# The GRU's old-slot gate products from fp16 parts, z made by ScalarE, first loads and all engine orders rearranged

**Trace summary.** How to read it: one execution, slowest core, us unless ns; L and a number is a source line. 1 busy time by engine, 2 the same in 40 slices (tenths; PEclk the granted TensorE clock), 3 DMA queues, 4 the chain that set the end, 5 groups by cost and what they waited for, 6 DMA issues and landing times.

```text
span 121.1 us, 5554 instructions; the slowest of 8 cores (118.5 to 121.1 us)
## 1 busy us (share of the span) xinstructions
PE 98.7 (81%) x1884; PEld 90.3 (75%) x1884; DVE 98.1 (81%) x311; ACT 84.5 (70%) x221; POOL 69.6 (57%) x107
## 2 busy tenths in 40 slices
PE   0043280998799999999999999999897996999991
PEld 0023070787579999999999999998896986999991
DVE  1338889897998888788888999888987568999792
ACT  3025937979999897855869565798873688777930
POOL 5200209397995849897887978798894702005000
PEclk9999999999999999999999999999999589999999
DMA  2699999995000000000000000000000000000000
GB/s 48 133 305 327 307 231 337 417 330 235 0 5 0 5 5 5 0 8 5 0 8 0 5 0 5 8 3 5 3 5 0 5 3 0 8 0 5 19 0 19
DMA packets 2266, 8.50 MB, mean 70 GB/s; under 512 B 384, under 2 KB 960, under 8 KB 1728
## 3 DMA queue, kind: packets, MB, share of 16 engines
q1 hardware_dynamic: 1952, 7.96, 20.9%
q10 hardware_dynamic: 288, 0.20, 0.8%
HBM read 8.05 MB, written 0.11 MB: 67 GB/s over the span
## 4 chain that ended last, share of the span: by engine, by line
PE 58%; issue 12%; POOL 9%; DMA 8%; DVE 5%; ACT 5%; SPq 1%; DVEq 0%; POOLq 0%; ACTq 0%
PE unit_ps L454 9%; PE score_ps L349 8%; DMA ctx_raw<-ctx 8%; PE score_ps L439 7%; PE unit_ps L403 5%; PE unit_ps L368 5%; PE unit_ps L286 5%; PE unit_ps L380 5%; POOL attn L1030 3%; PE unit_ps L392 2%; PE score_ps L357 2%; PE unit_ps L329 2%; PE unit_ps L385 2%; PE unit_ps L395 2%; ACT ctx_cols L687 2%
## 5 line engine op out<-in xcount | busy, mean ns | idle before, releaser
L1030 POOL TENSOR_TENSOR attn<-soft,attn 125x336 f16<-125x336 f32 x24 | 20.4, 856 | 2.8 <-ACT attn L731 2.6
L349 PE MATMUL score_ps<-qk,ctx_cols 128*128 128x56 f16 x432 | 15.0, 189 | 0.9 <-ACT ctx_cols L687 0.7
L349 PEld LDWEIGHTS score_ps<-qk,ctx_cols 128*128 128x128 f16 x432 | 13.8, 98 | 2.3 <-issue 2.2
L994 POOL TENSOR_TENSOR ctx_raw<-ctx_raw,ctx_rstd 128x768 f32<-128x768 f32 x6 | 11.7, 1958 | 5.4 <-DVE ctx_rstd L1159 5.4
L454 PE MATMUL unit_ps<-w_t,hidden 128*128 128x128 f16 x192 | 12.3, 219 | 1.3 <-DVE hidden L1301 1.2
L1220 DVE SCALAR_TENSOR_TENSOR soft<-score_ps,rden 125x336 f32<-125x336 f32 x24 | 12.1, 502 | 0.8 <-DVE rden L1214 0.7
L1210 DVE TENSOR_REDUCE den<-score_ps 125x6 f32<-125x336 f32 x24 | 11.8, 497 | 0.9 <-ACT score_ps L726 0.7
L439 PE MATMUL score_ps<-ycols,w_t 128*128 128x112 f16 x192 | 12.4, 228 | 0.1
L1036 POOL TENSOR_TENSOR w_t<-w_raw,w_t 128x512 f16<-128x512 f32 x10 | 11.6, 1157 | 1.5
L454 PEld LDWEIGHTS unit_ps<-w_t,hidden 128*128 128x128 f16 x192 | 11.0, 98 | 1.8 <-issue 1.5
L286 PE MATMUL unit_ps<-ident,ctx_rows 128*128 128x128 f16 x96 | 9.2, 250 | 3.9 <-ACT ctx_cols L687 3.3
(11 more groups left out here) (136 smaller groups left out, 264.2 us busy)
## 6 DMA issues: line engine op xcount, KB each, us to landing
w_raw<-w1t SPq DMA_DIRECT2D x2, 1024.0 KB, 16.4
w_raw<-w2t SPq DMA_DIRECT2D x2, 1024.0 KB, 20.7
ctx_raw<-ctx SPq DMA_DIRECT2D x2, 768.0 KB, 11.2
ctx_raw<-ctx SPq DMA_DIRECT2D x2, 384.0 KB, 7.1
ctx_raw<-ctx SPq DMA_DIRECT2D x1, 672.0 KB
gru_sb<-gru_wt SPq DMA_DIRECT2D x1, 384.0 KB, 10.4
qkv_sb<-wqkv ACTq DMA_DIRECT2D x1, 192.0 KB, 6.8
x_in<-x SPq DMA_DIRECT2D x1, 112.0 KB, 2.7
```

The costliest lines, as they stand in the source:

```text
L349: mm = pe.matmul(score_ps[:, 2 * (s % 2) + half, c * SLOTS:(c + 1) * SLOTS], ctx_cols[:, 2 * b + half, cp, c, :], qk[:, qp, b, :], start=( ...
L994: nc.gpsimd.tensor_tensor(rows, rows, ctx_rstd[:, j].unsqueeze(2).to_broadcast([128, HALF, D]), ALU.mult).then_inc(scaled_by_pool, 1)
L1030: nc.gpsimd.tensor_tensor(attn[0:TP, s % ARING, LO, chunks_of(half)], soft[0:TP, s % SRING, chunks_of(half)], attn[0:TP, s % ARING, HI, ch ...
```

**Starting point.**

| | us |
|---|---|
| time, median of 3 runs (122.95 to 123.6) | 123.02 |
| the profiled execution's own time | 122.77 |
| its span on the slowest core (cores 118.5 to 121.1) | 121.1 |
| busy: PE, DVE, ACT, POOL | 98.7, 98.1, 84.5, 69.6 |

**Computes.**

```python
# x (32, 56, 128), ctx (32, 1500, 128), all fp32; _layernorm as usual
k_proj, v_proj = rmsnorm(ctx, w) @ Wk.T, rmsnorm(ctx, w) @ Wv.T
for _ in range(3):                                   # slots starts as layernorm(x)
    q_proj = rmsnorm(slots, slot_norm_w) @ Wq.T
    scores = einsum('bkd,bmd->bkm', q_proj, k_proj) * SCALE
    attn = softmax(scores, axis=-2)                  # over the 56 slots
    attn = attn / (sum(attn, axis=-1) + EPS)
    updates = einsum('bkm,bmd->bkd', attn, v_proj)
    # GRU: gx from updates, gh from the old slots
    gx, gh = updates @ wih.T + bih, slots @ whh.T + bhh
    r, z = sigmoid(xr + hr), sigmoid(xz + hz)
    n = tanh(xn + r * hn)
    slots = (1 - z) * n + z * slots
x = x + slots
# then x = x + FFN(layernorm(x)): 8 experts, top 2, each gelu(x @ w1.T) @ w2.T, 128 -> 512 -> 128
```

**Change tried.** The old slots h and their gate weights are each split into two fp16 parts, and `gates_of_slots` makes 9 fp16 matmuls of 56 columns in place of 3 fp32 ones. The weights, and those of `value_gate_product`, are scaled by 64, which the following functions take back in their scale. ScalarE casts the high parts (`slot_weights_hi`, `first_h_hi`, `h_hi`), VectorE makes the weights' low part and GpSimd the slots' low part. z = 0.5 * z_tanh + 0.5 moves from GpSimd to ScalarE. x is issued on ScalarE's queue, the first context half first on SyncE's, and wqkv third on SyncE's. The call lists of TensorE, ScalarE, GpSimd and VectorE are rearranged throughout, of which the start of TensorE's is shown here. `value_gate_product` comes before the context's second transpose, the first two `gates_of_slots` directly after the first scores.

```diff
-            sp.dma_start(x_in[:], rows_of(x)).then_inc(x_loaded, DMA)
             load_ctx(0, slice(0, HALF), ctx_loaded[0])
             load_ctx(0, slice(HALF, CHUNKS), ctx_loaded[1])
+            sp.dma_start(qkv_sb[:].rearrange("p k d -> p (k d)"), wqkv).then_inc(qkv_loaded, DMA)
...
+                pe.wait_ge(h16_ready, s + 1)
+                if s == 0:
+                    pe.wait_ge(wh_ready, 1)
                 for k, (part, cols) in enumerate(((0, GATE_R), (1, GATE_Z), (2, GATE_HN))):
-                    mm = pe.matmul(bank_of(s)[:, cols], wh_t[:, part * D:(part + 1) * D], h[:, s % NB, :],
-                                   start=(k == 0), stop=False, skip_group_check=True)
+                    for n, (wp, hp) in enumerate(PRODUCTS):
+                        mm = pe.matmul(bank_of(s)[:, cols], wh16[:, wp, part * D:(part + 1) * D], h16[:, hp, s % NB, :],
+                                       start=(k == 0 and n == 0), stop=False, skip_group_check=True)
                 mm.then_inc(ghn_mm, 1)
 
...
             query_key_product()
             first_queries()
+            turn_ctx(0, HI)
             spread_first_rstd()
-            turn_ctx(0, HI)
+            value_gate_product()
             turn_ctx(0, LO)
             turn_ctx(1, HI)
             turn_ctx(1, LO)
             turn_ctx(2, HI)
-            value_gate_product()
             scores(0, 0)
+            gates_of_slots(0)
+            gates_of_slots(1)
             turn_ctx(2, LO)
...
+            def slot_weights_hi():
+                act.wait_ge(gru_loaded, DMA)
+                nc.scalar.mul(wh16[:, HI, :], wh_t[:, :], GATE_UP).then_inc(wh_hi_ready, 1)
+
+            def first_h_hi():
+                act.wait_ge(first_h_ready, NB)
+                nc.scalar.copy(h16[:, HI], h[:, :, :]).then_inc(h16_hi_ready, NB)
+
+            def h_hi(s):
+                act.wait_ge(h_ready, s - NB + 1)
+                wait_reuse(act, ghn_mm, s - NB + 1)
+                nc.scalar.copy(h16[:, HI, s % NB, :], h[:, s % NB, :]).then_inc(h16_hi_ready, 1)
+
...
                 nc.scalar.activation(z_tanh[:, s % 2, :], bank_of(s)[:, GATE_Z], ACT.Tanh,
-                                     bias=half_rz[:, 1:2], scale=0.5).then_inc(gates_tanh, 1)
+                                     bias=half_rz[:, 1:2], scale=0.5 / GATE_UP).then_inc(gates_tanh, 1)
                 nc.scalar.activation(bank_of(s)[:, GATE_R], bank_of(s)[:, GATE_R], ACT.Tanh,
-                                     bias=half_rz[:, 0:1], scale=0.5).then_inc(gates_tanh, 1)
+                                     bias=half_rz[:, 0:1], scale=0.5 / GATE_UP).then_inc(gates_tanh, 1)
+
+            def z_of_tanh(s):
+                act.wait_ge(gates_tanh, 2 * s + 1)
+                wait_reuse(act, cand_scaled, s - 1)
+                wait_reuse(act, zh_ready, s - 1)
+                nc.scalar.activation(z_gate[:, s % 2, :], z_tanh[:, s % 2, :], ACT.Copy, bias=0.5, scale=0.5).then_inc(z_ready, 1)
 
             def candidate(s):
                 act.wait_ge(npre_ready, s + 1)
                 cand = bank_of(s)[:, GATE_XN]
-                nc.scalar.activation(cand, cand, ACT.Tanh, bias=vec[:, BIH_N:BIH_N + 1])\
+                nc.scalar.activation(cand, cand, ACT.Tanh, bias=vec[:, BIH_N:BIH_N + 1], scale=1.0 / GATE_UP)\
                     .then_inc(cand_ready, 1)
 
...
+            act.dma_start(x_in[:], rows_of(x)).then_inc(x_loaded, DMA)
             act.dma_start(small_sb[:], small).then_inc(small_loaded, DMA)
-            act.dma_start(qkv_sb[:].rearrange("p k d -> p (k d)"), wqkv).then_inc(qkv_loaded, DMA)
...
+            def first_h_lo():
+                pool.wait_ge(h16_hi_ready, NB)
+                nc.gpsimd.tensor_tensor(h16[:, LO], h[:, :, :], h16[:, HI], ALU.subtract).then_inc(h16_ready, NB)
+
+            def h_lo(s):
+                pool.wait_ge(h16_hi_ready, s + 1)
+                nc.gpsimd.tensor_tensor(h16[:, LO, s % NB, :], h[:, s % NB, :], h16[:, HI, s % NB, :], ALU.subtract)\
+                    .then_inc(h16_ready, 1)
+
...
             def keep_slots(s):
 
-                pool.wait_ge(gates_tanh, 2 * s + 1)
-                wait_reuse(pool, cand_scaled, s - 1)
-                nc.gpsimd.tensor_scalar(z_gate[:, s % 2, :], z_tanh[:, s % 2, :], 0.5, 0.5, ALU.mult, ALU.add)\
-                    .then_inc(z_ready, 1)
                 pool.wait_ge(z_ready, s + 1)
                 wait_reuse(pool, h_ready, s - 1)
...
+            def slot_weights_lo():
+                dve.wait_ge(wh_hi_ready, 1)
+                nc.vector.scalar_tensor_tensor(out=wh16[:, LO, :], in0=wh_t[:, :], scalar=GATE_UP,
+                                               in1=wh16[:, HI, :], op0=ALU.mult, op1=ALU.subtract).then_inc(wh_ready, 1)
+
```

More of the change, by code:

```diff
@@ L485, in _ @@
             scores(2, 0)
+            shift(1, 1)
+            update_hi(0, 0)
             turn_ctx(5, LO)
             turn_ctx(6, HI)
-            update_hi(0, 0)
             update_hi(0, 1)
-            shift(1, 1)
+            shift(2, 0)
+            update_lo(0, 0)
+            update_lo(0, 1)
             scores(2, 1)
             turn_ctx(6, LO)
[L493 to L498, removed]
             update_hi(1, 0)
-            turn_ctx(7, LO)
+            update_hi(1, 1)
             gates_of_updates(0)
[L502 to L506, removed]
             update_lo(1, 0)
             update_lo(1, 1)
+            shift(2, 1)
+            turn_ctx(7, HI)
+            turn_ctx(7, LO)
+            scores(3, 0)
+            gates_of_updates(1)
+            gates_of_slots(2)
+            shift(3, 0)
+            gates_of_slots(3)
+            scores(3, 1)
             queries(4)
-            shift(3, 1)
             update_hi(2, 0)
-            gates_of_updates(1)
-            spread_rstd(4)
             update_lo(2, 0)
@@ L555, in _ @@
             scores(7, 1)
+            shift(7, 0)
             gates_of_updates(5)
+            spread_rstd(8)
             gates_of_slots(7)
-            shift(7, 0)
-            spread_rstd(8)
+            shift(7, 1)
             update_hi(6, 0)
@@ L569, in _ @@
             gates_of_updates(6)
+            gates_of_slots(8)
+            shift(8, 1)
+            spread_rstd(9)
             update_hi(7, 0)
-            spread_rstd(9)
-            gates_of_slots(8)
+            update_lo(7, 0)
             update_hi(7, 1)
-            shift(8, 1)
-            update_lo(7, 0)
             update_lo(7, 1)
             scores(9, 0)
+            scores(9, 1)
             queries(10)
-            scores(9, 1)
             gates_of_updates(7)
+            gates_of_slots(9)
             shift(9, 0)
@@ L588, in _ @@
             update_lo(8, 1)
+            scores(10, 0)
             queries(11)
-            scores(10, 0)
             scores(10, 1)
-            gates_of_updates(8)
-            spread_rstd(11)
             shift(10, 0)
             update_hi(9, 0)
+            spread_rstd(11)
+            gates_of_updates(8)
+            shift(10, 1)
+            update_lo(9, 0)
             update_hi(9, 1)
-            update_lo(9, 0)
+            scores(11, 0)
             update_lo(9, 1)
-            scores(11, 0)
             scores(11, 1)
-            shift(10, 1)
             shift(11, 0)
+            gates_of_slots(10)
+            shift(11, 1)
             gates_of_updates(9)
-            shift(11, 1)
-            gates_of_slots(10)
             gates_of_slots(11)
@@ L818, in _ @@
             attn_hi(0, 1)
+            weights_hi(1)
             copy_turned(5, LO)
+            weights_hi(2)
+            exponentials(2, 0)
+            attn_hi(1, 0)
+            attn_hi(1, 1)
             rows_hi(7)
-            halve_ghn(1)
             copy_turned(6, HI)
-            exponentials(1, 1)
-            weights_hi(0)
+            weights_hi(3)
             copy_turned(6, LO)
-            attn_hi(1, 0)
+            gate_tanh(0)
+            z_of_tanh(0)
+            exponentials(2, 1)
@@ L840, in _ @@
-            weights_hi(3)
+            z_of_tanh(1)
+            h_hi(4)
+            candidate(1)
             sum_of_squares(4)
             copy_q(4)
[L843 to L849, removed]
             weights_hi(4)
             square_h(5)
-            weights_hi(5)
+            exponentials(3, 1)
+            qk_hi(4)
+            sum_of_squares(5)
@@ L853, in _ @@
+            halve_ghn(3)
+            copy_q(5)
+            attn_hi(3, 0)
+            h_hi(5)
             gate_tanh(2)
+            z_of_tanh(2)
             attn_hi(3, 1)
-            sum_of_squares(5)
+            candidate(2)
+            qk_hi(5)
             exponentials(4, 0)
-            copy_q(5)
-            candidate(2)
-            halve_ghn(4)
[L860 to L865, removed]
@@ L866, in _ @@
-            gate_tanh(3)
+            square_h(6)
+            exponentials(4, 1)
+            h_hi(6)
+            sum_of_squares(6)
+            attn_hi(4, 0)
+            copy_q(6)
+            gate_tanh(3)
+            halve_ghn(4)
```

(128 more changed lines are left out.)

328 lines of the change are left out of this document (165 added, 163 removed).

**Estimate beforehand.** TensorE was taken to set the pace from 35 to 85 us. From 123.0 us, 2.9 us in the steps and 0.8 us at the start came off, giving 119.3 us, between 117.3 and 121.3 us.

**After the run.** Slower: a run takes 1.0% more time than it did.

The changed kernel took 124.5 us (median of 4 runs, 124.17 to 124.82), the kernel before 123.23 us beside it; the ratio is 1.0101 with a 95% interval of 1.0057 to 1.0145. The forecast was 119.3 us. Every ratio here compares fast executions alone, since each kernel also has a slower state, so a ratio can differ a little from the quotient of the medians.

What follows compares the result with a forecast made beforehand.

Steps and rivals of the forecast that it cites:

- 2.9 us in the interleaved steps: Interleaved steps: what was to stay of about 4.5 us saved on TensorE after short waits between full engines.
- 0.8 us at the start: Before the first scores: value_gate_product, 1.39 us on the chain, moves into TensorE's empty time; about 0.8 us comes through.
- The saving in the steps: Old slots' gate products: fp16 saves 0.45 us a step, 5.4 us over 12, about 4.5 us without two steps outside saturation.
- an allowance for short waits: Interleaved steps: waits between full engines with fixed lists eat a good third of about 4.5 us, leaving 2.9 us.
- The size of the product: Old slots' gate product, each step: 9 fp16 matmuls take about 0.24 us where 6 passes took 0.69 us.
- what it does less there comes off the path: 35 to 85 us: TensorE sets the pace, so its saved work shortens the path as far as the next engine allows.
- The way to the slower side: Interleaved steps: TensorE waits 0.5 us a step for slots' parts from ScalarE and GpSimd, 6 us in all; slower: chance 0.07.

**Why the prediction was wrong.**

The forecast missed by 5.2 us. Most of that is savings that did not arrive (2.9 us in the interleaved steps, 0.8 us at the start); that the kernel became slower than before, by 1.3 us, is the work of the load of x, which reached each core too late and moved the start by 1.4 us.

**The loads were not in the sum, and they are the main cause of the loss.** The forecast took the order of the first loads as of no weight, without a reason. Issued at the same 1.06 us but on ScalarE's queue, while the context went out on SyncE's, the 112 KB of x landed after 5.9 us and not after 2.7 us. VectorE's first use of it moved from 3.5 to 6.5 us on the mean core, and the first gates of updates from 38.6 to 40.0 us. With x alone put back to the head of SyncE's queue the changed kernel went from 1.0101 to 0.9958 of the kernel before; with all first loads put back its first gates came at 38.6 us again; the new loads alone, in the old kernel, made it 1.0217. The page DMA: Bandwidth & Descriptors of the Trainium skill says in its section Issuing engines are not separate DMA queues that transfers run on the same 16 DMA engines and interleave, whichever engine issued them. The trace agrees: a queue of its own did not make x early.

**The saving in the steps, 4.5 us on TensorE and 2.9 us after an allowance for short waits, did not arrive.** The size of the product was nearly right: 0.23 to 0.39 us on the chain for 9 matmuls where 0.24 was forecast, and by busy time 5.1 us in place of 9.5, so 4.4 us less over 12 steps where 5.4 were counted. The failed step is "what it does less there comes off the path". A run added the fp16 products to the old lists and left out the casts and subtractions that split the slots from the fifth step on; its stretch from the first to the last gates of updates took 53.3 us, the same as with fp32 products. TensorE's 9.9 of 10 us busy was read as the limit. The steps were held at the same rate by something else. Taking 2.6 us of work from VectorE (32.6 of 37 us busy) or 7.6 us from GpSimd (31.6 of 37) as well moved the stretch by 0.0 and 0.4 us, so neither is it alone. What is left is a loop of waits through the fixed lists of the engines: in one step the chain leaves TensorE at the end of a gates product, goes over ScalarE and VectorE, and is back 3.0 us later with the scores. This is argued and not shown. The third that was allowed for short waits was in truth the whole. The trace of the kernel before held a warning: at 75.6 us its chain left TensorE for GpSimd and stayed mostly there up to 90 us. But the steps ahead of that point did not get shorter either (the eighth gates of updates came 35.3 us after the first without TensorE's fp32 work, and 35.1 us after it with that work), so a chain that lies on one engine proves its price no better than a busy share does.

**The casts were counted only among the short waits.** Added to the old lists, the fp16 products and their casts lengthened the steps by 0.9 us (53.3 to 54.2 us on the mean core), and without the casts the 0.9 us were gone. In the new lists no cost of theirs shows: with x in time the steps took 53.6 us with the fp16 products and the casts, and 53.9 us with neither. What the steps take above the 53.3 us of the kernel before is there without any cast, so it belongs to the new lists or to z on ScalarE.

**The 0.8 us at the start did not arrive.** The product of value and gate weights did move into idle time. Yet with x in time the first scores came at 23.6 us, as in the kernel before (23.7 us): VectorE's qk, which they need, was ready 0.6 us later (22.9 against 22.3 us), and the transpose ahead of them waited 1.59 us for a cast of ScalarE that stands behind a wait for VectorE in the new list. The forecast had named VectorE and ScalarE as what holds back 0.6 of the 1.4 us; the work around them held back all. Which place in VectorE's list delays qk was not tried. What the fp16 products bring, they bring here: with fp32 products in the same new lists the first gates of updates come 1.5 us later (40.1 against 38.6 us), as two of them stand right behind the first scores, and the kernel takes 1.4 us more.

**The way to the slower side had the time, by luck, and not the mechanism.** It named 124.5 us, from TensorE waiting for the new parts of the slots. The trace shows 0.0 us of idle time before the gate products.

Not settled: which wait of the loop would have to go first for the steps to get shorter. Also open is what spreads the cores of the changed kernel: with a granted clock of 1.00 all through the steps seven of them took 53.1 to 54.1 us, where the kernel before took 53.3 to 53.4 us on all eight. The clock has a small part: the slowest core, with a granted clock of 0.83 from 75 to 85 us, took 55.0 us, which is 0.2 us on the mean of the eight.

**What to carry to other kernels.**

An engine that is busy 99% of a stretch is not proof that its work is the price of it: when a second engine is at 88% and all run fixed lists, take the work away first, without the work on other engines that the change brings, and look whether the stretch moves at all. Put the smallest load on which the first chain hangs ahead of the large ones, in time and not only on another queue. When a matmul of 1.4 us is moved out of the way of the first scores, read what else they wait for: here an operand from VectorE came 0.6 us later in the new lists and a cast of ScalarE stood in the way, and nothing was won.

**What the hardware showed that was not expected.**

VectorE and GpSimd held each other up. VectorE's scaling of one context half (two fp32 inputs in SBUF) took 0.96 us when it began 0.21 us before GpSimd's scaling, and 2.22 us when it began 0.26 us after it. The low part of the gate weights took 0.56 us when it began first and 1.82 us when it began behind GpSimd's operation. The page SBUF — State Buffer of the Trainium skill says in its section SBUF: two separate sides that the two share a port pair, and that a VectorE operation with two SBUF inputs and a GpSimd operation that reads SBUF hold it for a whole instruction, whichever starts first. The trace agrees: in both cases VectorE's operation began 1.4 us before GpSimd's running one ended, ended 0.8 and 0.4 us after it, and took 1.26 us more. GpSimd paid in its turn: its operation took 2.08 us where VectorE began first and 1.68 us where it began first itself.

With the fp16 products in the old lists, both orders of VectorE's two operations gave the same sum, 0.56 + 2.22 and 0.96 + 1.82 us, where the kernel before has 0.96 us alone, and in both the first gates came at 40.7 us in place of 38.6 us. So these 1.8 us are most of the 2.1 us lost there; no run moved the new operation away from GpSimd's scaling to prove it.

TensorE's granted clock fell on 6 of 8 cores of the changed kernel between 20 and 32 us (on two of them to 0.60 on average from 25 to 32 us); on the slowest core it fell late in a stretch of 5 us, 20 to 25 us, in which TensorE was busy for 1.44 us. The kernel before held 1.00 there on all cores, and with x in time the changed kernel's clock fell on 6 cores as well, so it is not the late x that does it. It cost nothing that shows there: all eight cores took 15.0 us from the first scores to the first gates, whether the clock had fallen or not.
